# Second layer: a second pair of PSUM banks for the scores of a stream that runs alone

### Which function is being tuned?

```python
def _L1_attn_ref(...):                       # 16 heads of 32, in groups of 4 heads here
    ...                                      # q, k, v = x @ w_qkv; rope; layernorm of q and k per head
    a = jnp.einsum('bhnd,bhmd->bhnm', q, k) ** 4
    a = jnp.tril(a)
    denom = jnp.sum(a, axis=-1, keepdims=True)
    out = jnp.einsum('bhnm,bhmd->bhnd', a / denom, v)
    ...                                      # out @ w_out

def _L1_xattn_ref(...):                      # 16 query heads, 4 key heads, keys and values from ctx_512
    ...                                      # rms norm, rope
    scores = jnp.einsum('bgnqd,bgkd->bgnqk', qg, k) * scale
    scores = jnp.where(causal, scores, -1e30)
    attn = jax.nn.softmax(scores, axis=-1)
    out = jnp.einsum('bgnqk,bgkd->bgnqd', attn, v)
    ...                                      # out @ w_out.T

x = _layernorm(x + _L1_attn_ref(x, ...), axis=-1)
x = _layernorm(x + _L1_xattn_ref(x, ctx_512, ctx_512, ...), axis=-1)
```

### What was edited?

Two small functions choose the banks. In `poly` of sequence 0 the second score of each step goes to banks 4 and 5; in `soft` of sequence 3 every odd step's score goes to banks 0 and 1. In these two cases a score waits for the read before the last one instead of the last one. ScalarE reads from the same banks. Everything else, and the three stretches in which both streams run, is as before.

```diff
--- before.py
+++ after.py
@@ -879,6 +879,11 @@
     return POLY_COUNT[name] * b + n
 
 
+def poly_score_bank(b, pair):
+
+    return 4 if b == 0 and pair else 0
+
+
 def poly_tensor(nc, st, sem, pe, b):
 
     base, nth, A, M = SECOND_PERIOD * b, poly_nth, st.poly, PolyPlan
@@ -946,11 +951,14 @@
             pe.wait_ge(sem["qk_rotated"], nth("qk_rotated", b, 3 * NT))
             pe.wait_ge(sem["q_kept"], nth("q_kept", b, NT))
             pe.wait_ge(sem["k_kept"], nth("k_kept", b, NT))
-        else:
+        elif b:
             pe.wait_ge(sem["squared"], nth("squared", b, n))
+        elif n >= 2:
+            pe.wait_ge(sem["squared"], nth("squared", b, n - 1))
+        first = poly_score_bank(b, pair)
         for q in range(2):
             part = slice((2 * pair + q) * HD, (2 * pair + q + 1) * HD)
-            last = nc.tensor.matmul(st.ps[:, q, 0:S - i * P], A.kT[part, g, i * P:(i + 1) * P], A.qT[part, g, i * P:S],
+            last = nc.tensor.matmul(st.ps[:, first + q, 0:S - i * P], A.kT[part, g, i * P:(i + 1) * P], A.qT[part, g, i * P:S],
                                     start=True, stop=True, tile_position=((2 * pair + q) * HD, 0))
         last.then_inc(sem["qk_psum"], 1)
 
@@ -1043,7 +1051,8 @@
         act.wait_ge(sem["qk_psum"], nth("qk_psum", b, 2 * m + pair + 1))
         if m >= 2:
             act.wait_ge(sem["pv_done"], nth("pv_done", b, m - 1))
-        nc.scalar.activation(A.sq[:, m % 2, 2 * pair:2 * pair + 2, 0:w], st.ps[:, 0:2, 0:w], ACT.Square
+        first = poly_score_bank(b, pair)
+        nc.scalar.activation(A.sq[:, m % 2, 2 * pair:2 * pair + 2, 0:w], st.ps[:, first:first + 2, 0:w], ACT.Square
                              ).then_inc(sem["squared"], 1)
 
     def invert(g):
@@ -1194,6 +1203,11 @@
     return SOFT_COUNT[name] * b + n
 
 
+def soft_score_bank(b, n):
+
+    return 0 if b == NB - 1 and n % 2 else 4
+
+
 def soft_tensor(nc, st, sem, pe, b):
 
 
@@ -1259,11 +1273,14 @@
         if n == 0:
             pe.wait_ge(sem["max_kept"], nth("max_kept", b, 1))
             pe.wait_ge(sem["max_placed"], nth("max_placed", b, 32))
-        else:
+        elif b < NB - 1:
             pe.wait_ge(sem["exped"], nth("exped", b, n))
+        elif n >= 2:
+            pe.wait_ge(sem["exped"], nth("exped", b, n - 1))
+        first = soft_score_bank(b, n)
         for q in range(2):
             part = slice(q * PAD, (q + 1) * PAD)
-            last = nc.tensor.matmul(st.ps[:, 4 + q, 0:S - i * P], A.kT[part, pair // 2, i * P:(i + 1) * P],
+            last = nc.tensor.matmul(st.ps[:, first + q, 0:S - i * P], A.kT[part, pair // 2, i * P:(i + 1) * P],
                                     A.qT[part, pair, i * P:S], start=True, stop=True, tile_position=(q * PAD, 0))
         last.then_inc(sem["qk_psum"], 1)
 
@@ -1373,7 +1390,8 @@
         act.wait_ge(sem["qk_psum"], nth("qk_psum", b, n + 1))
         if n >= ERING:
             act.wait_ge(sem["eT_used"], nth("eT_used", b, n - ERING + 1))
-        nc.scalar.activation(A.eT[:, n % ERING, :, 0:w], st.ps[:, 4:6, 0:w], ACT.Exp).then_inc(sem["exped"], 1)
+        first = soft_score_bank(b, n)
+        nc.scalar.activation(A.eT[:, n % ERING, :, 0:w], st.ps[:, first:first + 2, 0:w], ACT.Exp).then_inc(sem["exped"], 1)
 
     def invert(pair):
         half = P // 2 * (1 - pair % 2)
```

### Where does the old version spend its time?

One profiled execution on the slowest core, in us unless ns is written; L12 is line 12 of the kernel. 1 busy time (PEld: TensorE's weight loads), 2 busy tenths in 40 slices (PEclk: granted clock), 3 DMA queues, 4 the chain that ended last, 5 costly groups with the idle time before them and its releaser, 6 DMA issues. The chain is left out here.

```text
span 2884.5 us, 30761 instructions
## 1 busy us (share of the span) xinstructions
PE 2544.0 (88%) x9729; PEld 1133.5 (39%) x9730; DVE 1193.7 (41%) x1787; ACT 682.2 (24%) x1307; POOL 831.8 (29%) x876
## 2 busy tenths in 40 slices
PE   4569989989989678998998999786999899999987
PEld 1133343443444324334433433322444455555533
DVE  3847638539521235435533633521410122222237
ACT  1021130130121233263253334222100011111122
POOL 3617327228110312231221322110070022222245
PEclk7579989999989868799989989568999999999998
DMA  6401041042040100001000100004250256556446
GB/s 234 150 0 52 26 131 56 22 132 88 15 160 6 63 1 19 16 1 48 15 1 1 48 1 1 29 1 147 108 208 7 89 178 213 200 189 202 140 125 193
DMA packets 133301, 239.34 MB, mean 83 GB/s; under 512 B 12016, under 2 KB 64368, under 8 KB 133200
## 3 DMA queue, kind: packets, MB, share of 16 engines
q1 hardware_dynamic: 107600, 154.09, 16.1%
q0 software_dynamic: 25600, 83.91, 8.5%
HBM read 223.94 MB, written 88.21 MB: 108 GB/s over the span
## 5 line engine op out<-in xcount | busy, mean ns | idle before, releaser
L383 POOL TENSOR_TENSOR large<-xpT,dbc 128x512 f32<-128x512 f32 x224 | 291.6, 1330 | 87.3 <-DMA dbc<-delta_rows 63.0
L426 DVE TENSOR_TENSOR_SCAN large<-ps,large 128x512 f32<-128x512 f32 x256 | 291.0, 1199 | 36.4 <-POOL large L383 36.4
L2048 PE MATMUL ps_expert<-w_gu,rowsT 128*128 x768 | 268.0, 492 | 7.9 <-DMA w_dn<-in_w_dn 7.8
L906 PE MATMUL ps<-large,x_inT 128*128 128x512 f32 x384 | 196.1, 638 | 10.9 <-SPq L1557 10.0
L1137 DVE TENSOR_TENSOR sq<-sq 128x2048 f32<-128x2048 f32 (+1 forms) x64 | 95.5, 1492 | 247.2 <-POOL sq L1092 247.2
L2068 PE MATMUL ps_expert<-w_dn,hT_exp 96*128 x384 | 180.8, 592 | 0.6 <-DVE hT_exp L2107 0.6
L2048 PEld LDWEIGHTS ps_expert<-w_gu,rowsT 128*128 128x128 f32 x768 | 139.3, 191 | 87.5 <-issue 11.2
L266 PE MATMUL ps<-large,ones_at 128*32 128x512 f32 x512 | 82.1, 718 | 86.2 <-DVE large L426 86.2
L1458 DVE TENSOR_REDUCE most<-ps 128x2 f32<-128x256 f32 (+3 forms) x128 | 103.5, 824 | 126.4 <-PE ps L1244 126.1
L2144 POOL DMA_DIRECT2D expert_out<-y_exp x96 | 52.3, 545 | 353.2 <-ACT y_exp L2122 346.8
L1421 POOL TENSOR_SCALAR_AFFINE_SELECT eT<-eT 128x256 f32<-128x256 f32 x128 | 71.4, 558 | 265.8 <-ACT eT L1376 265.8
(11 more groups left out here) (279 smaller groups left out, 3857.8 us busy)
## 6 DMA issues: line engine op xcount, KB each, us to landing
w_gu<-in_w_gu SPq DMA_DIRECT2D x96, 768.0 KB
w_dn<-in_w_dn SPq DMA_DIRECT2D x96, 384.0 KB
expert_rows<-zeros SPq DMA_DIRECT2D x4, 6144.0 KB, 26.7
rows<-expert_rows POOLq DMA_DIRECT2D x96, 256.0 KB, 3.0
expert_out<-y_exp POOLq DMA_DIRECT2D x96, 256.0 KB, 2.4
dbc<-delta_rows SPq DMA_DIRECT2D x64, 256.0 KB, 3.1
x<-x SPq DMA_DIRECT2D x12, 1024.0 KB, 4.6
x_inT<-in_xT SPq DMA_DIRECT2D x4, 1024.0 KB, 6.7
```

The source lines that it names most:

```text
L383: nc.gpsimd.tensor_tensor(A.u[:, i % RING, :], A.xpT[:, c, :], A.dbc[:, s % DRING, :], ALU.mult).then_inc(sem["product"], 1)
L426: nc.vector.tensor_tensor_scan(A.h[:, i % HRING, :], decay_ps[:, c, s:s + 1].to_broadcast([P, S]), A.u[:, i % RING, :], 0.0, ALU.mult, ALU ...
L906: last = nc.tensor.matmul(st.ps[:, n, :], st.xT_in[:, k, j * P:(j + 1) * P], st.w_qkv[:, k, n * E:(n + 1) * E], start=(k == 0), stop=(k == ...
L2048: last = nc.tensor.matmul(ps[:, 2 + p, 0:2 * INNER], rowsT[:, p, k, :], w_gu[:, bass.ds(at, 1), k, :].rearrange("p a n -> p (a n)"), start ...
```

### What were the times without the change?

| what | value |
|---|---|
| time, median of 3 runs | 2889.92 us (2884.8 to 2892.06) |
| the profiled execution's own time, and its span | 2886.3 us, 2884.5 us |
| PE busy over the span | 2544.0 us (88%) |
| ACT busy over the span | 682.2 us (24%) |
| mean granted TensorE clock | 0.904 |
| `poly` of sequence 0, first square to last `weigh` | 1012.0 to about 1096 us |
| `soft` of sequence 3, first score to last `weigh` | 1909.9 to about 1970 us |

### What was predicted before the run?

TensorE was taken to bound both lone streams, stopping for ScalarE to empty the only pair of score banks. Waits of 9 us in `soft` and 9 in `poly` gave 2872 us; 5 us from the clock made it 2867, range 2850 to 2877.

### Did it help?

The edit saved 1.1% of the run time.

The changed kernel takes 2857.39 us in the median of 4 runs (2855.16 to 2858.85), beside 2890.99 us for the kernel before (2884.8 to 2894.39): 33.6 us less, a ratio of 0.9885 with a 95% interval of 0.9867 to 0.9904. The profiled execution took 2855.16 us, its span is 2853.4 us, its mean granted clock 0.909.

A forecast was written before the change was run, and what follows sets the result against it.

The forecast's parts named there:

- The direction and the chance given to it: Whole kernel: faster by over 0.3%, chance 0.93; within 0.3%, 0.05; slower by over 0.3%, 0.02.
- That `soft` would win 9 us because nearly all of its waits go: Lone `soft` of sequence 3: of about 10 us TensorE idle time before scores, nearly all goes, 9 us.
- That `poly` would win 9 us of waits: Lone `poly` of sequence 0: waits for the square go, 2.3 us a group, 9 us in 4 groups.
- 0.91 + 0.32 = 1.23 us: Lone `poly`: wait that only moves ahead of the weighing, which needs the division; not won.
- That the change only removes waits and adds or moves nothing in TensorE's work: Both lone streams: the change adds no work and removes only TensorE's waits for score banks, 18 us in sum.
- That the clock would give 5 us, with up to 15 if the whole low stretch went: Lone `poly`, mostly at clock 0.50: fewer gaps lift part to full clock, 5 us counted; all would give some 15.
- That denser work might make the clock of lone `soft` fall: Lone `soft`: clock falls to 0.50, 30 us lost, about 2911 us; chance of slower by over 0.3% was 0.02.

### Why was the prediction right, and where it was not?

The time lay in the range: 2867 us was forecast, between 2850 and 2877, and 2857.4 us was measured. The direction and the chance given to it held. The gain was 33.6 us and not 23, and the reasoning found only the smaller part of it. That the time still fell inside the range is in part luck: 9 us of waits that were counted on did not come, and an overlap that was not in the sum more than made up for them.

**The main cause.** By the profiles the larger part of the gain is lone `poly`, the attention with the fourth power of the first sequence: 85.88 us before, 62.49 after, 23.4 us. (A second profile of the old program there gave 82.31 us, one of the new 63.14.) It was won because the two score calls of a step now run at the same time in different rows of the TensorE array, and because less of the stage runs at the low clock, not because TensorE stands idle less. TensorE's busy time there fell from 69.70 to 44.76 us for the same 384 matmuls, while its idle time rose from 16.18 to 17.73 us. The second part is lone `soft`, the softmax attention of the last sequence, 60.48 to 48.07 us, where nearly all is idle time gone. With the `poly` half of the change alone the kernel took 2872.1 us, 19.5 us less; with the `soft` half alone 2874.7 us, 16.9 us less.

**That `soft` would win 9 us because nearly all of its waits go: right.** Its idle time fell from 10.56 to 0.23 us, 10.3 us for the 9, and 2.1 us of busy time went beside it, with a clock of 0.94 for 0.92. With this half of the change alone the stage took 48.03 us again.

**That `poly` would win 9 us of waits, the 1.12, 0.70 and 0.48 us ahead of three of the four second scores of a group: this step failed.** The waits went, and as much came back behind them. The forecast saw that the weighing waits for the division, and put that wait at 0.91 + 0.32 = 1.23 us. It measured 2.81 us: TensorE reaches the weighing earlier, and VectorE first does the square of 2.29 us and then the division of 0.68 us. A wait of 1.27 us for VectorE's square in the step with 128 queries is new as well. The 1.23 us had been read in a group at the low clock, where slow scores (1.65 us with 384 queries, for 0.91 at full clock) covered more of that chain. Without the overlap most of the 9 us would have come: with the new banks but the scores forced one after another the idle time was 71.50 - 60.11 = 11.4 us, some 2.2 us of it waits of 0.16 us that the forcing itself adds. An estimate from these is 9 us of idle time for the 16.2 before, 7 us less, though the wait for the division was 2.34 us there too. So it is the missed overlap, below, that turned the rest of these waits into new ones.

**That the change only removes waits and adds or moves nothing in TensorE's work: this was the missing step.** The sum took each score at its old length. In the old trace 4 score instructions of 512 queries took 1.13 us, then came the wait, then 4 more took 1.13 us; after it 8 take 1.14 us. Only with 384 queries nothing is won: 8 take 1.83 us, twice the 0.91 us of 4, since the second score there still waits for ScalarE. The second score took 1.13, 0.70 and 0.49 us at full clock with 512, 256 and 128 queries, 2.32 us a group, 9.3 us in four groups. So of the 24.9 us of busy time 9.3 us are the overlap priced at full clock, and the other 15.6 us go with the clock, 0.62 before and 0.79 after. With TensorE made to finish the first score before the second, everything else kept, lone `poly` took 71.5 us (72.5 us in the version with only this half), 9.0 and 9.4 us longer than with the overlap. The totals show less of it: 5.0 us in the whole change (2862.4 for 2857.4 us), nothing in the half (2871.7 and 2872.1 us), and why is open. The rival, that the waits for the square were the cost, explains less: with those waits put back ahead of the weighing and the overlap kept, the stage took 68.1 us, 5.6 us longer in one profile, while the kernel's total, 2853.3 us, was not longer at all.

**That the clock would give 5 us, with up to 15 if the whole low stretch went: right in direction, too small.** This term of the sum was mis-sized. The 15.6 us above are three times the 5 counted, and as much as was named for the whole low stretch, though the clock had only come to 0.79. Both levels show in the trace of the new kernel, a clock of 0.50 from 1016 to 1025 us and of 1.00 from 1026 to 1035.5 us. The page "TensorE: Matmul & The Clock Gate" of the Trainium skill, "Part 1: The HAM clock gate", names two states, 1.2 and 2.4 GHz, and the trace agrees. The clock of lone `poly` was 0.62 and 0.67 in two profiles of the old program, 0.69 with the gaps filled by idle matmuls, 0.74 twice with the banks but no overlap, 0.71 with the overlap but the waits, 0.79 and 0.78 with both gone. So filling the gaps alone did not do it, though that kernel's median, 2883.6 us, was 8.0 us under the old one's, which its profile does not explain. What made the clock rise, and how the 23.4 us are to be divided between the overlap, the waits and the clock, was not settled.

**That denser work might make the clock of lone `soft` fall: it did not**, with 0.94 over the stage.

### What carries over to other kernels?

When a change gives a buffer of its own to work that waited, ask not only which wait goes but which instructions then come to stand side by side: matmuls that use different rows of the array, and may start together, take the time of one. Follow each wait that goes to the next one behind it, in the program order of the other engines and at the clock at which the stage will run, before counting it as won. Where the clock moves between its levels, compare stages between the same two instructions of the program, and split them into busy and idle, since a total can hide 5 to 9 us. But take more than one profile: one and the same stage differed by 3.6 us from profile to profile.

### What did the runs show of the hardware?

- Two score calls in different row groups of the array took 1.14 us together and 1.13 us each (2.09 and 2.08 us at the low clock). The four heads together then outran ScalarE: two squares of 1.02 us stand against 1.14 us of scores, and the score after them waits 0.54 us for a square. The page "TensorEngine Tiling (Array Packing)" of the Trainium skill warns of this in "PSUM Bottleneck", that packing speeds up TensorE and not the reads out of PSUM; the trace agrees.
- Banks of their own were not enough for two score calls to overlap: with 384 queries the second had to wait for ScalarE's earlier square, and both took 1.83 us, twice the 0.91 us of one.
- TensorE waiting on its own semaphore between two matmuls stood idle for 0.16 us.
- The same program gave lone `poly` 85.88 and 82.31 us in two profiles, at a clock of 0.62 and 0.67 with nearly the same idle time. The untouched stretch with both streams took 813.9 to 815.5 us in six profiles, but 807.4 and 809.6 us in two, with 731.2 and 734.8 us of busy time for 737 to 739.
- A stage can be at the low clock while TensorE is almost always busy: in the kernel before, from 1860 to 1880 us, in the 32-row products of `soft` of sequence 3 that come ahead of its scores, it was busy for 19.21 of 20 us at a granted clock of 0.50.
